# Loading the adjacency of the second product straight into the matmul's ring, by DMAs that GpSimd issues

**Profiler page.** How to read it: one execution, slowest core, us unless ns; L and a number is a source line. 1 busy time by engine, 2 the same in 40 slices (tenths; PEclk the granted TensorE clock), 3 DMA queues, 4 the chain that set the end, 5 groups by cost and what they waited for, 6 DMA issues and landing times.

```text
span 633.8 us, 9357 instructions
## 1 busy us (share of the span) xinstructions
PE 562.8 (89%) x3392; PEld 499.9 (79%) x3392; DVE 340.2 (54%) x1294; ACT 380.8 (60%) x573; POOL 68.3 (11%) x69
## 2 busy tenths in 40 slices
PE   6999299999999999999766868999999999999950
PEld 5878278888888888777545757999999999999940
DVE  3796685959595869838626632005501460147455
ACT  2654335565556455578892777567856785687721
POOL 2560000000000000202102000001200210112011
PEclk9999889999999999999896978999999999999985
DMA  8979997668594959000021326886777678768720
GB/s 309 388 277 413 388 363 292 266 265 330 201 378 169 388 194 391 8 2 0 2 71 63 133 72 244 294 283 260 302 274 266 265 276 291 270 236 324 263 104 33
DMA packets 22558, 148.06 MB, mean 234 GB/s; under 512 B 2416, under 2 KB 3056, under 8 KB 6128
## 3 DMA queue, kind: packets, MB, share of 16 engines
q1 hardware_dynamic: 22512, 147.47, 62.2%
HBM read 143.26 MB, written 4.19 MB: 233 GB/s over the span
## 4 chain that ended last, share of the span: by engine, by line
PE 75%; DVE 8%; DMA 6%; ACT 6%; issue 4%; POOL 0%; POOLq 0%; DVEq 0%; SPq 0%; ACTq 0%
PE banks L423 30%; PE banks L445 19%; PE banks L447 18%; DMA raw<-in_adj_cols_dram 5%; PE banks L466 5%; DVE marks L531 4%; ACT feats L289 2%; ACT ring L254 1%; PE banks L407 1%; DVE feats L657 1%; PE banks L458 1%; DMA wide<-in_x_cols_dram 1%; DVE nodes L522 1%; ACT L232 1%; ACT x1T L271 1%
## 5 line engine op out<-in xcount | busy, mean ns | idle before, releaser
L445 PE MATMUL banks<-feats,ring 128*128 128x260 f32 x1024 | 248.7, 286 | 15.1 <-DVE nodes L540 10.5
L423 PE MATMUL banks<-feats,ring 128*128 128x512 f32 x1024 | 241.3, 397 | 12.3 <-DVE nodes L540 12.2
L447 PE MATMUL banks<-feats,ring 128*128 128x256 f32 x1024 | 247.6, 283 | 0.0
L423 PEld LDWEIGHTS banks<-feats,ring 128*128 128x128 f32 x1024 | 193.4, 189 | 57.8 <-issue 13.1
L445 PEld LDWEIGHTS banks<-feats,ring 128*128 128x128 f32 x1024 | 195.5, 191 | 16.2 <-issue 10.9
L447 PEld LDWEIGHTS banks<-feats,ring 128*128 128x128 f32 x1024 | 195.7, 191 | 0.1
L254 ACT ACTIVATE ring<-marks 128x2048 fp32r<-128x2048 uint8 x64 | 122.5, 1914 | 103.1 <-PE banks L423 99.9
L531 DVE TENSOR_SCALAR_CACHE_REDUCE marks<-raw 128x512 uint8<-128x512 f32 x256 | 158.8, 681 | 31.7 <-DMA raw<-in_adj_cols_dram 18.2
L254 ACT ACTIVATE ring<-raw 128x2048 fp32r<-128x2048 f32 x64 | 121.4, 1910 | 51.5 <-PE banks L447 51.5
L724 DVE COPY alpha<-wide 128x8 f32<-128x8 f32 (+1 forms) x5 | 0.8, 169 | 102.7 <-ACT junk L298 102.7
L466 PE MATMUL banks<-w_sb,x1T 128*128 128x256 f32 x128 | 37.9, 424 | 12.1 <-ACT x1T L271 12.1
(11 more groups left out here) (101 smaller groups left out, 323.4 us busy)
## 6 DMA issues: line engine op xcount, KB each, us to landing
raw<-in_adj_cols_dram SPq DMA_DIRECT2D x128, 1024.0 KB, 5.0
wide<-in_x_cols_dram SPq DMA_DIRECT2D x8, 512.0 KB, 14.1
wide<-in_x_dram SPq DMA_DIRECT2D x4, 1024.0 KB, 11.6
out_dram<-nodes SPq DMA_DIRECT2D x8, 512.0 KB, 8.4
w_sb<-in_w_dram SPq DMA_DIRECT2D x2, 256.0 KB, 4.0
bias_sb<-in_bias_dram SPq DMA_DIRECT2D x1, 128.0 KB, 6.9
```

The lines of the kernel that those rows point to most:

```text
L423: last = pe.matmul(acc[:, i, :], ring[:, n % RING, c, i * P:(i + 1) * P], feats[:, C * q + c, 0:2 * F], start=(q == 0 and c == 0), stop=(q ...
L445: pe.matmul(acc[:, i, 0:G], columns, feats[:, t, F:FW], start=(t == 0), stop=False)
L447: last = pe.matmul(acc[:, i, 0:F], columns, feats[:, t, 0:F], start=False, stop=(t == T - 1))
```

**Starting point.**

| | before |
|---|---|
| median of 3 runs, us | 636.35 (636.23 to 637.06) |
| profiled execution, us | 635.99 |
| its span, us | 633.8 |
| TensorE matmul busy | 562.8 us (89%) |
| ACT busy | 380.8 us (60%) |
| GpSimd (POOL) busy | 68.3 us (11%) |
| ACT conversions of the second product | 64, 1910 ns each |
| TensorE busy from 400 to 600 us | 50.00 of each 50 us |
| start of the second product's fifth chunk | 375.83 us |
| start of its seventh chunk, after 3.15 us idle that a conversion ended | 386.95 us |

**Task.**

```python
A = (adj != 0)
x1 = layernorm(x + A @ (x @ W0 + b) / deg)          # first product; deg = column sums of A
XW = mobius_matvec(W1, x1)                          # x1 @ W1, scaled row by row with tanh, artanh
gamma = 2 / (1 - sum(XW * XW))
nom, denom = adj @ (gamma * XW), adj @ (gamma - 1)  # second product
two_mean = nom / denom
a_mean = two_mean / (1 + sqrt(1 - sum(two_mean ** 2)))
u = relu(logmap0(mobius_scalar_mul(sum(adj), a_mean)))
out = layernorm(x1 + expmap0(u))
```

**Patch.** SyncE loads only the first product's chunks, and ACT converts only those. For the second product GpSimd issues one DMA per chunk, from the float32 adjacency in memory into the float32r slot of the ring, once the chunk that held the slot has been multiplied; TensorE waits for the DMA's semaphore. These DMAs stand in GpSimd's program between its powers: the fifth one (`load_again(4)`) behind the last power of the middle, the later ones in turn with the three powers of each group, which are placed behind the loads of turns 1, 3 and 5 of a block. The ring stays at three slots.

```diff
@@ sync
-                if n >= CHUNKS + RAW:
-                    sp.wait_ge(ring_ready, n - RAW + 1)
...
-            for n in range(CHUNKS, 2 * CHUNKS):
-                load_chunk(n)
@@ gpsimd
+            def load_again(m):
+                n = CHUNKS + m
+                pool.wait_ge(chunk_done, n - RING + 1)
+                pool.dma_start(ring[:, n % RING, :, :], adj_cols[m // Q, m % Q]).then_inc(slot_landed[n % RING], 16)
...
             spread_roots(3)
+            load_again(0)
             length(2)
+            load_again(1)
+            load_again(2)
             spread_roots(4)
+            load_again(3)
             length(3)
             length(4)
-            for g in range(len(SECOND)):
-                at = slice(*SECOND[g])
-                power(pair_roots[:, :, at], pair[:, :, at], halves[:, :, at])
-                power(one["u_norm"][:, at], one["u_square"][:, at], halves[:, 0, at])
-                power(one["rstd"][:, at], one["variance"][:, at], exponents[:, 0, at])
+            load_again(4)
+            ends = {end // C - 1: g for g, (_, end) in enumerate(SECOND)}
+            for m in range(5, CHUNKS + RING):
+                if m < CHUNKS:
+                    load_again(m)
+                b, turn = divmod(m - RING, Q)
+                g = ends.get(b - 1)
+                if g is not None:
+                    at = slice(*SECOND[g])
+                    if turn == 1:
+                        power(pair_roots[:, :, at], pair[:, :, at], halves[:, :, at])
+                    if turn == 3:
+                        power(one["u_norm"][:, at], one["u_square"][:, at], halves[:, 0, at])
+                    if turn == 5:
+                        power(one["rstd"][:, at], one["variance"][:, at], exponents[:, 0, at])
+            at = slice(*SECOND[-1])
+            ... the same three powers for the last group
@@ scalar: the eight convert(CHUNKS + i) of the middle and those of the loop over blocks are removed
@@ tensor, chunk1(m)
-                n = CHUNKS + m
-                pe.wait_ge(ring_ready, n + 1)
+                s = (CHUNKS + m) % RING
+                pe.wait_ge(slot_landed[s], 16 * (m // RING + 1))
```

More of the change, by code:

```diff
@@ L96, in adj_resnorm @@
         raw_landed = [sem(f"raw_landed{i}") for i in range(RAW)]
+        slot_landed = [sem(f"slot_landed{i}") for i in range(RING)]
         const_ready = sem("const_ready")
@@ L136, in load_chunk @@
             def load_chunk(n):
-                if RAW <= n < CHUNKS + RAW:
+                if n >= RAW:
                     sp.wait_ge(marked, n - RAW + 1)
-                if n >= CHUNKS + RAW:
-                    sp.wait_ge(ring_ready, n - RAW + 1)
-                sp.dma_start(raw[:, n % RAW, :, :], adj_cols[(n % CHUNKS) // Q, n % Q])\
+                sp.dma_start(raw[:, n % RAW, :, :], adj_cols[n // Q, n % Q])\
                     .then_inc(raw_landed[n % RAW], 16)
@@ L245, in convert @@
             def convert(n):
[L246 to L251, removed]
+                act.wait_ge(marked, n + 1)
                 if n >= RING:
                     act.wait_ge(chunk_done, n - RING + 1)
-                act.activation(ring[:, n % RING, :, :], src, ACT.Copy).then_inc(ring_ready, 1)
+                act.activation(ring[:, n % RING, :, :], marks[:, n % BYTES, :, :], ACT.Copy).then_inc(ring_ready, 1)
             def wait_tile(b, c):
@@ L343, in _ @@
             store_mx(23)
-            convert(CHUNKS)
             act.wait_ge(scale_ready, 2)
@@ L347, in _ @@
             high_features(3)
-            convert(CHUNKS + 1)
             store_high(Q - 1)
@@ L354, in _ @@
             function(slice(16, 24), ACT.Tanh, ACT.Ln)
-            convert(CHUNKS + 2)
             act.wait_ge(scale_ready, 3)
@@ L358, in _ @@
             high_features(5)
-            convert(CHUNKS + 3)
             function(slice(24, 28), ACT.Ln, ACT.Tanh)
@@ L363, in _ @@
             high_features(6)
-            convert(CHUNKS + 4)
             store_x1T(28)
@@ L367, in _ @@
             store_mx(31)
-            convert(CHUNKS + 5)
             function(slice(28, 32), ACT.Ln, ACT.Tanh)
@@ L372, in _ @@
             high_features(7)
-            convert(CHUNKS + 6)
-            convert(CHUNKS + 7)
             ends = {end // C - 1: g for g, (_, end) in enumerate(SECOND)}
@@ L378, in _ @@
                 for q in range(2, Q + 2):
-                    n = CHUNKS + Q * b + q
-                    if Q <= n - CHUNKS < CHUNKS and n < 2 * CHUNKS:
-                        convert(n)
                     if q == 9:
@@ L443, in chunk1 @@
                         t = C * q + c
-                        columns = ring[:, n % RING, c, i * P:(i + 1) * P]
+                        columns = ring[:, s, c, i * P:(i + 1) * P]
                         pe.matmul(acc[:, i, 0:G], columns, feats[:, t, F:FW],
```

**Predicted.** The prediction took TensorE's 3.82 us chunks to bound the second product, with stops for loads queued behind GpSimd's powers. It summed 636.35 + 18 (late loads) - 4 (middle) to about 650 us, 8 times in 10 between 639 and 670.

**Outcome.** New time over old: 1.0282, so slower.

The kernel became slower: 654.12 us (median of 4 runs, 652.75 to 657.25) against 636.6 us before, a ratio of 1.0282 (95% interval 1.0241 to 1.0322). The profiled execution took 652.75 us with a span of 650.6 us; before it was 635.99 and 633.8, so the two profiles differ by 16.8 us. In both, 24 us pass between TensorE's last matmul and the end; the whole difference lies before that.

A forecast was written before the change was run, and what follows sets the result against it.

The forecast's parts named there:

- The main cause: In the second product, GpSimd's loads queue behind powers that wait for VectorE, so they leave late and TensorE stands.
- The conversions save nothing in the second product: From 400 to 600 us TensorE never stops, so removing 64 conversions there saves nothing; a chunk takes 3.82 us.
- The part between the two products (the middle) comes forward 7 to 11 us, of which 4 are kept: About four 1.9 us conversions leave the middle's chain, 7 to 11 us; the fifth load behind its last power leaves 4.
- Each group of eight tiles costs 6 us, 18 in all: In three second-product blocks, late loads of turns 4 and 6 stop TensorE about 4 and 2 us; groups of four fit.
- The rivals, loads that all land in 3 or in 9 us: GpSimd's loads: 3 us, with 11 us middle gain, gives about 634 us; 9 us passes 670. Chance of any faster result 0.12.

**Why the prediction was right, and where its parts were not.**

The forecast was 650 us, with 639 to 670 as its range; the kernel took 654.12. The direction and the main cause hold.

**The main cause.** The second product runs in eight blocks of eight 1 MB chunks, and after the second, fourth and sixth block a group of eight finished tiles asks GpSimd for two square-root steps, `u_norm` and `rstd`. GpSimd runs its program in order, and the change put loads that TensorE needs on time behind these steps, which wait for VectorE. In the fifth block GpSimd waited 5.83 us for the one and 6.74 us for the other, and the loads behind them left about 5 and 6.5 us after their slots were free. Moving the two steps behind later loads, and nothing else, took the kernel from 654.12 to 642.98 us; with the output stores also held to the end it took 635.22 us, 0.26% under the kernel before. So it is neither the ring of three slots nor GpSimd's converting DMA that made the kernel slow.

**The conversions save nothing in the second product.** Right: TensorE's beat is 3.82 us with them and without.

**The part between the two products (the middle) comes forward 7 to 11 us, of which 4 are kept.** Right in size, and in mechanism as far as the trace shows (no run takes out the middle's conversions alone): the middle's last square root on GpSimd ended at 370.6 us instead of 381.0, the load behind it needed 5.2 us, and the second block began 3.3 us earlier. With three loads put ahead of that square root the kernel took 644.35 us, 9.8 less.

**Each group of eight tiles costs 6 us, 18 in all.** The waits came when forecast: in the fifth block GpSimd began the two steps 22.2 and 31.7 us into the block, where I had 22.5 and 32.5. The sum was near too (5.0, 6.7 and 7.9 us, 19.6 in all), but it is composed otherwise, and this is the step that missed; that the time came so near is partly luck. I gave the late loads about 4 and 2 us a group, with 6 us for a load to land. It lands in 5.3, and the stops are 2.2 and 2.0 us in the third block, 2.1 and 1.3 in the fifth. With the output stores held to the end, so that the late loads alone act, a group cost 4.5 to 5.0 us instead of 6, 14.1 in all. Two terms that the sum lacked filled the gap of 5.5 us:

- *The output stores.* The prediction took away SyncE's loads and did not ask what stands behind them in SyncE's program. The first store moved from 592 to 459 us, into the second product. A load that left on time just behind the stores of a group took 8.9 to 10.0 us to land instead of 5.3, in every run with early stores whose loads left one by one; in the changed kernel TensorE stood 1.0 and 1.2 us for two of them. Holding the stores back to the end gave 5.4 us in the changed kernel (648.71 us), and 7.8 us with the two steps moved first.
- *The clock.* Behind the first stop of the fifth and of the seventh block (2.1 and 2.5 us) TensorE's granted clock fell for most of a chunk, at 1.6 us each. Behind the stop of the third block (2.2 us) it did not. With the stores held, the profiled execution had no such fall, so 3.2 of the 5.5 us by which it is shorter are the clock's. Both falls had begun before the stores of their group left (at 519.0 against 524.83 us in the fifth block); that the stores have a part in them is not shown.

**The rivals, loads that all land in 3 or in 9 us.** The first did not occur. Loads of 9 us and more did, but only beside stores.

Two expectations failed because they left out the stores. Moving both steps should have given about 634 us and gave 642.98; moving `rstd` alone should have given 642 to 645 us and gave 652.12, because the stores follow `rstd` and met another load. A third failed otherwise: moving `u_norm` alone should have given 651 to 657 and gave 660.98. Three loads piled up behind `rstd` and left together, TensorE stood 6.2 to 6.4 us in each group, and the chunk behind the stop ran at a mean granted clock of 0.55 to 0.68, which cost 1.7 to 2.7 us more.

What stays open: part of the 1.2 us in the second product with both causes removed, and whether SyncE could issue these loads. The Trainium skill ("DMA: Bandwidth & Descriptors", section "SWDGE vs HWDGE vs iDMA") says that a DMA into float32r always casts and that casts go from GpSimd only. No run here issues such a load from another queue. Of the 1.2 us, 0.8 are two chunks of 4.25 and 4.19 us whose loads took 7.5 and 7.4 us with no store under way; in both a transfer of instructions, named in the last section, had begun about 1 us behind the load.

**What to carry to other kernels.**

Work that is moved to an "idle" engine joins a queue: ask for every wait in that queue whether it can come due later than the work behind it, and put a deadline load ahead of it or behind a moment when the request has surely come. Ask also what was held back by the work that you take away; here the output stores were, and behind all loads they had done no harm. When one of two waits in a queue is removed, look at the other first: here removing one of them gained 2 us or lost 7, and the gain came with both.

**What the runs showed of the hardware that was not expected.**

Stores and loads share the DMA engines at a high price for the single load. Two stores of 512 KB that left at 465.41 us and a 1 MB load that left at 465.58 us made the load take 9.03 us; from 400 to 461 us, without stores, 16 such loads landed in 5.3 us in the median. The Trainium skill ("DMA: Bandwidth & Descriptors", section "SWDGE vs HWDGE vs iDMA") says that each DMA engine has separate inner queues for DMAs from GpSimd and from SyncE and serves them in turn. This case agrees: stores from SyncE's queue that left within 0.2 us of GpSimd's load held it up, and did not wait behind it (the two landed in 3.4 and 8.1 us). The Trainium skill ("DMA: Bandwidth & Descriptors", section "Anatomy of one DMA — SWDGE (gpsimd) path") fits 2.0 us plus the bytes at 436 GB/s, by which 1 MB takes an estimated 4.4 us. The measured 5.2 to 5.3 us is longer, with about 270 GB/s flowing.

Small transfers of instructions were felt too. Every 15 us or so the DMA engines bring 16 KB on the queue that the profile lists as "q8 instruction". In the run with both steps moved and the stores held, from 400 to 600 us, 12 chunk loads had such a transfer begin within 1.5 us of their leaving and took 5.1 to 7.5 us to land, 6.55 in the median; the loads next behind these took 5.0 to 6.8 us, and the other 28 took 5.0 to 5.5. No run moves these transfers, so that they are the cause is not tested.

TensorE's clock did not fall by the length of the stop alone: after 2.2 us of standing (third block) it stayed at 2.4 GHz, after 2.1 us (fifth block) it fell to 1.2 GHz, in the same run. The mean granted clock of the chunk behind it was 1.00 in the one and 0.69 in the other. With the stores held it stayed at 1.00 after 2.4 us too (seventh block). The chunk behind the stop, third block of the changed kernel and seventh block with the stores held:

```profile
453.26:457.18 3.92, 3.92 (x33) 3.92 (x33) 2.45 (x15) 2.26 (x9) 1.26 (x1) 1.00 0.48 188
```

```profile
585.11:589.01 3.90, 3.90 (x33) 3.90 (x33) 2.48 (x15) 2.26 (x9) 1.21 (x1) 1.00 0.47 185
```
